# Quantised feed-forward: fp32 rows turned with the rounding constant in them, output norm moved behind the rounding

**Trace summary.** The page is one execution under the profiler, slowest core; times in us unless marked ns, Lnnn a source line. Parts: engine busy times, 40 slices in busy tenths (PEclk is TensorE's granted clock), DMA queues, the critical chain, the costliest instruction groups (busy, mean ns, idle before and its releaser), DMA issues. The chain is left out here.

```text
span 2136.4 us, 61112 instructions
## 1 busy us (share of the span) xinstructions
PE 1842.8 (86%) x21586; PEld 1358.8 (64%) x21586; DVE 1382.4 (65%) x3373; ACT 1011.1 (47%) x2025; POOL 1010.1 (47%) x1077
## 2 busy tenths in 40 slices
PE   7999979997999499948888599999999999984664
PEld 4777758886888377736665367676666767662332
DVE  3777765775877544425555367777777767655998
ACT  2555543442111034425555245555555555534997
POOL 1333331221777524368662245656565655642433
PEclk8999998998999699969999699999999999986766
DMA  6311117993221299643330101010101010001111
GB/s 191 106 35 36 35 35 268 331 330 120 68 52 49 78 297 293 196 131 109 119 97 24 51 26 35 27 36 27 36 27 36 26 38 25 21 9 31 59 59 43
DMA packets 157246, 192.98 MB, mean 90 GB/s; under 512 B 27987, under 2 KB 140758, under 8 KB 157157
## 3 DMA queue, kind: packets, MB, share of 16 engines
q1 hardware_dynamic: 146885, 189.20, 28.3%
q0 software_dynamic: 10272, 2.62, 0.6%
HBM read 140.91 MB, written 77.51 MB: 102 GB/s over the span
## 5 line engine op out<-in xcount | busy, mean ns | idle before, releaser
L3020 DVE TENSOR_REDUCE xa_kq<-xa_A 100x4 f32<-100x1444 f32 x128 | 212.7, 1661 | 157.4 <-PE xa_A L2688 157.4
L2847 ACT ACTIVATE xa_prob<-xa_A 121x1600 f32<-121x1600 f32 x96 | 144.4, 1504 | 232.8 <-PE xa_A L2715 232.8
L2923 POOL TENSOR_TENSOR xa_prob<-xa_prob,xa_exp_bias 121x1600 f32<-121x1600 f32 x64 | 228.6, 3572 | 41.7 <-ACT xa_prob L2847 41.7
L1438 POOL DMA_INDIRECT slot_rows<-rt_x_again,rt_slot_u x150 | 155.2, 1035 | 68.0 <-issue 62.5
L2948 POOL TENSOR_TENSOR xa_o_rstd<-xa_o_var,xa_power 100x1 f32<-100x1 f32 x32 | 17.8, 555 | 238.5 <-DVE xa_o_var L3060 238.5
L2715 PEld LDWEIGHTS xa_A<-xa_q2T,xa_kqT 17*121 17x121 f32 x3072 | 92.3, 184 | 45.7 <-issue 28.3
L2688 PE MATMUL xa_A<-xa_kqT 16*100 16x361 f32 x1024 | 111.7, 506 | 6.5 <-ACT xa_prob L2847 6.3
L1685 POOL DMA_INDIRECT contrib<-ex_y,ex_place_u x64 | 62.2, 973 | 115.9 <-ACT ex_y L1737 103.1
L2715 PE MATMUL xa_A<-xa_q2T,xa_kqT 17*121 17x100 f32 x3072 | 108.5, 279 | 4.8 <-DVE xa_kq L3020 4.2
L2632 PE MATMUL xa_C<-xa_wk,xa_rows_T 128*121 128x256 f32 x384 | 100.9, 400 | 2.0 <-ACT xa_rows_T L2827 2.0
L2632 PE MATMUL xa_C<-xa_wv,xa_rows_T 128*121 128x256 f32 x384 | 101.8, 402 | 0.0
(11 more groups left out here) (355 smaller groups left out, 4970.5 us busy)
## 6 DMA issues: line engine op xcount, KB each, us to landing
ex_w<-in_w13T SPq DMA_DIRECT2D x64, 352.0 KB, 7.9
contrib<-xs_zero SPq DMA_DIRECT2D x30, 640.0 KB
la_rows<-contrib SPq DMA_DIRECT2D x16, 1200.0 KB
xs_ctxT<-in_ctxT SPq DMA_DIRECT2D x32, 512.0 KB
xa_rows_t<-in_ctx SPq DMA_DIRECT2D x96, 121.0 KB
ex_w<-in_w2T SPq DMA_DIRECT2D x64, 176.0 KB
slot_rows<-xs_zero SPq DMA_DIRECT2D x32, 272.0 KB
ex_x_t<-slot_rows SPq DMA_DIRECT2D x64, 136.0 KB, 5.5
```

The lines of the kernel that those rows point to most:

```text
L1438: nc.gpsimd.indirect_dma_start(slot_rows, bass.IndirectOffsetOnAxis(slot_u[:, k, n:n + 1], 0), x_again[:, k, :], None, bounds_check=SLOTS ...
L2847: nc.scalar.activation(prob[:, n, :].rearrange("p (h a) -> p h a", h=HPG), A[:ROWS, :, 0:G * T], ACT.Exp, scale=EXP_SCALE).then_inc(exp_re ...
L2923: nc.gpsimd.tensor_tensor(chunk, chunk, exp_bias[:, n, :].unsqueeze(1).to_broadcast([ROWS, HEADS, T]), ALU.mult).then_inc(biased, 1)
L3020: nc.vector.tensor_reduce(kq[:T, k, NCH, 4 * j:4 * j + 4, DH:DH + 1].rearrange("p h o -> p (h o)"), A[:T, :, 0:src_len], axis=AXIS_X, op=A ...
```

**Timings so far.**

- time, median of 3 runs: 2139.66 us (2136.46 to 2141.44)
- profiled execution, its span: 2138.11 us, 2136.4 us
- busy over the span: PE 86%, DVE 65%, ACT 47%, POOL 47%
- last stage, first TensorE work to end: 1953.6 to 2136.4 us
- 2040 to 2050 us (10 us): PE busy 5.72, DVE 9.39, ACT 8.82 us; granted clock 0.67
- 2070 to 2080 us: PE 6.41, DVE 9.84, ACT 8.86 us; granted clock 0.55
- 2080 to 2090 us: PE 4.94, DVE 9.39, ACT 8.88 us; granted clock 0.84
- 739 to 745 us (another stage): granted clock 0.50
- 750 to 760 us (another stage): granted clock 0.99

**Computes.**

```python
def rmsnorm(x, w):
    v = jnp.mean(jnp.square(x.astype(jnp.float32)), axis=-1, keepdims=True)
    x_hat = x * jax.lax.rsqrt(v + EPS_NORM)
    return (x_hat * w).astype(x.dtype)

def activation_quant(x):
    scale = 127.0 / jnp.clip(jnp.max(jnp.abs(x), axis=-1, keepdims=True), EPS_Q, None)
    return jnp.clip(jnp.round(x * scale), -128, 127) / scale
...
    h = bitlinear(x, norm1_w, w1)
    h = act_scale * jnp.square(jax.nn.relu(h)) + act_bias
    y = bitlinear(h, norm2_w, w2)
    return y
...
x = _layernorm(x + _L1_ffn_ref(x, ...), axis=-1)
```

**Patch.** The two passes that take the constant away and write bf16 (`whole_h`, `whole_x`) are gone. TensorE turns the fp32 rows with the constant still in them, and it is taken away where the turned rows leave PSUM: for the hidden row in ScalarE's copy, as a bias; for x in a copy that moves from ScalarE to VectorE. `hn` and `xn` get two buffers each; the fp32 `TT` fills two banks of PSUM where bf16 filled one, and `Y` goes from two buffers to one. On VectorE, `finish` (output norm) and `residual` stand behind `scale_h` and `scale_x`.

```diff
-        TT = s.ps("TT", [P, FC, P], BF16)
-        TX = s.ps("TX", [P, F], BF16)
-        Y = [s.ps(f"Y{k}", [P, 512]) for k in range(2)]
+        TT = s.ps("TT", [P, FC, P])
+        TX = s.ps("TX", [P, 512])
+        Y = s.ps("Y", [P, 512])
...
                 def turn_x(b):
-                    pe.wait_ge(xi_ready, at(b, 1, 1))
+                    k = b[1] % 2
+                    pe.wait_ge(x_scaled, at(b, 1, 1))
                     pe.wait_ge(xiT_ready, at(b, 1, 0))
                     for c in range(KC):
-                        last = nc.tensor.transpose(TX[:, c * P:(c + 1) * P], xi[:, c * P:(c + 1) * P], identb[:])
+                        last = nc.tensor.transpose(TX[:, c * P:(c + 1) * P], xn[:, k, c * P:(c + 1) * P], ident[:])
...
                 def turn_h(b):
-                    pe.wait_ge(hi_ready, at(b, 1, 1))
+                    k = b[1] % 2
+                    pe.wait_ge(h_scaled, at(b, 1, 1))
                     pe.wait_ge(hiT_ready, at(b, 1, 0))
                     for c in range(FC):
-                        last = nc.tensor.transpose(TT[:, c, :], hi[:, c * P:(c + 1) * P], identb[:])
+                        last = nc.tensor.transpose(TT[:, c, :], hn[:, k, c * P:(c + 1) * P], ident[:])
...
                 def down(b):
-                    k = b[1] % 2
                     pe.wait_ge(hiT_ready, at(b, 1, 1))
-                    pe.wait_ge(r_ready, at(later(b, -2), 1, 1))
+                    pe.wait_ge(r_ready, at(b, 1, 0))
                     for c in range(FC):
-                        last = nc.tensor.matmul(Y[k][:, 0:D], hiT[:, c, :], w2t[:, c, :], start=(c == 0), stop=(c == FC - 1))
+                        last = nc.tensor.matmul(Y[:, 0:D], hiT[:, c, :], w2t[:, c, :], start=(c == 0), stop=(c == FC - 1))
...
-                def copy_x(b):
-                    act.wait_ge(x_turned, at(b, 1, 1))
-                    act.wait_ge(h_done, at(b, 1, 0))
-                    nc.scalar.activation(xiT[:].rearrange("p c t -> p (c t)"), TX[:, 0:KC * P], ACT.Copy).then_inc(xiT_ready, 1)
-
...
-                    nc.scalar.activation(hiT[:].rearrange("p c t -> p (c t)"), TT[:].rearrange("p c t -> p (c t)"), ACT.Copy).then_inc(hiT_ready, 1)
+                    nc.scalar.activation(hiT[:].rearrange("p c t -> p (c t)"), TT[:].rearrange("p c t -> p (c t)"), ACT.Identity,
+                                         bias=minus_round[:, 0:1]).then_inc(hiT_ready, 1)
...
-                def whole_h(b):
-                    dve.wait_ge(h_scaled, at(b, 1, 1))
-                    dve.wait_ge(h_turned, at(b, 1, 0))
-                    nc.vector.tensor_scalar(hi[:], hn[:], ROUND, 127.0, ALU.subtract, ALU.min).then_inc(hi_ready, 1)
-
-                def whole_x(b):
-                    dve.wait_ge(x_scaled, at(b, 1, 1))
-                    dve.wait_ge(x_turned, at(b, 1, 0))
-                    nc.vector.tensor_scalar(xi[:], xn[:], ROUND, 127.0, ALU.subtract, ALU.min).then_inc(xi_ready, 1)
...
+                def copy_x(b):
+                    dve.wait_ge(x_turned, at(b, 1, 1))
+                    dve.wait_ge(h_done, at(b, 1, 0))
+                    nc.vector.tensor_scalar(xiT[:].rearrange("p c t -> p (c t)"), TX[:, 0:KC * P], ROUND, 127.0, ALU.subtract, ALU.min).then_inc(xiT_ready, 1)
...
                         max_x(later(b, 3))
-                    if has(-2):
-                        finish(later(b, -2))
                     if has(0) or has(3):
                         scales(b, has)
-                    if has(-1):
-                        residual(later(b, -1), other)
                     if has(0):
                         scale_h(b)
                     if has(3):
                         scale_x(later(b, 3))
-                    if has(0):
-                        whole_h(b)
+                    if has(-2):
+                        finish(later(b, -2))
+                    if has(-1):
+                        residual(later(b, -1), other)
                     if has(3):
-                        whole_x(later(b, 3))
+                        copy_x(later(b, 3))
                     if has(-1):
                         moments(later(b, -1))
```

More of the change, by code:

```diff
@@ L3124, in bit_ffn @@
         ident = held.ident
-        identb = s.sb("identb", [P, P], BF16)
+        minus_round = s.sb("minus_round", [P, 1])
         x_t = s.sb("x_t", [P, 2, D])
@@ L3134, in bit_ffn @@
         eps = s.sb("eps", [P, 3])
-        xn = s.sb("xn", [P, D])
-        xi = s.sb("xi", [P, D], BF16)
+        xn = s.sb("xn", [P, 2, D])
         xiT = s.sb("xiT", [P, KC, P], BF16)
@@ L3142, in bit_ffn @@
         h = s.sb("h", [P, 2, F])
-        hn = s.sb("hn", [P, F])
-        hi = s.sb("hi", [P, F], BF16)
+        hn = s.sb("hn", [P, 2, F])
         hiT = s.sb("hiT", [P, FC, P], BF16)
@@ L3164, in bit_ffn @@
         xn_ready, hn_ready, x_max, h_max, scale_ready = (s.sem(n) for n in ("xn_ready", "hn_ready", "x_max", "h_max", "scale_ready"))
-        x_scaled, h_scaled, xi_ready, hi_ready = (s.sem(n) for n in ("x_scaled", "h_scaled", "xi_ready", "hi_ready"))
+        x_scaled, h_scaled = (s.sem(n) for n in ("x_scaled", "h_scaled"))
         x_turned, xiT_ready, h_done = (s.sem(n) for n in ("x_turned", "xiT_ready", "h_done"))
@@ L3321, in _ @@
             def _(act):
-                for sem in (x_squared, relu_done, h_squared, h_summed, h_ready, xiT_ready, hiT_ready):
+                for sem in (x_squared, relu_done, h_squared, h_summed, h_ready, hiT_ready):
                     act.sem_inc(sem, LEAD)
@@ L3380, in body @@
                         copy_h(b)
-                    if has(3):
-                        copy_x(later(b, 3))
                 periods(act, NT, FIRST, LAST, REACH, body)
@@ L3387, in _ @@
             def _(dve):
-                for sem in (xn_ready, hn_ready, x_max, h_max, x_scaled, h_scaled, xi_ready, hi_ready, r_ready, o_stats_ready, o_mv_ready, out_ready):
+                for sem in (xn_ready, hn_ready, x_max, h_max, x_scaled, h_scaled, xiT_ready, r_ready, o_stats_ready, o_mv_ready, out_ready):
                     dve.sem_inc(sem, LEAD)
@@ L3391, in _ @@
                     dve.sem_inc(sem, LEAD - 3)
-                nc.vector.tensor_copy(identb[:], ident[:]).then_inc(const_ready, 1)
+                nc.vector.memset(minus_round[:], -ROUND).then_inc(const_ready, 1)
                 nc.vector.tensor_scalar(a_root[:], a_s[:], 1.0 / F ** 0.5, None, ALU.mult).then_inc(const_ready, 1)
@@ L3398, in norm_h @@
                     dve.wait_ge(rms_ready, at(later(b, -1), 1, 1))
-                    dve.wait_ge(hi_ready, at(b, 1, 0))
-                    nc.vector.scalar_tensor_tensor(hn[:], h[:, k, :], rms[:, slot, 0:1], n2[:], ALU.mult, ALU.mult).then_inc(hn_ready, 1)
+                    dve.wait_ge(h_turned, at(b, 1, -1))
+                    nc.vector.scalar_tensor_tensor(hn[:, k, :], h[:, k, :], rms[:, slot, 0:1], n2[:], ALU.mult, ALU.mult).then_inc(hn_ready, 1)
                 def norm_x(b, slot):
@@ L3405, in norm_x @@
                     dve.wait_ge(rms_ready, at(later(b, -4), 1, 1))
-                    dve.wait_ge(xi_ready, at(b, 1, 0))
-                    nc.vector.scalar_tensor_tensor(xn[:], x_t[:, k, :], rms[:, slot, 1:2], n1[:], ALU.mult, ALU.mult).then_inc(xn_ready, 1)
+                    dve.wait_ge(x_turned, at(b, 1, -1))
+                    nc.vector.scalar_tensor_tensor(xn[:, k, :], x_t[:, k, :], rms[:, slot, 1:2], n1[:], ALU.mult, ALU.mult).then_inc(xn_ready, 1)
                 def max_h(b):
+                    k = b[1] % 2
                     dve.wait_ge(hn_ready, at(b, 1, 1))
-                    nc.vector.tensor_reduce(amax[:, 0:1], hn[:], axis=AXIS_X, op=ALU.max, apply_absolute_value=True).then_inc(h_max, 1)
+                    nc.vector.tensor_reduce(amax[:, 0:1], hn[:, k, :], axis=AXIS_X, op=ALU.max, apply_absolute_value=True).then_inc(h_max, 1)
                 def max_x(b):
+                    k = b[1] % 2
                     dve.wait_ge(xn_ready, at(b, 1, 1))
-                    nc.vector.tensor_reduce(amax[:, 1:2], xn[:], axis=AXIS_X, op=ALU.max, apply_absolute_value=True).then_inc(x_max, 1)
+                    nc.vector.tensor_reduce(amax[:, 1:2], xn[:, k, :], axis=AXIS_X, op=ALU.max, apply_absolute_value=True).then_inc(x_max, 1)
                 def scales(b, has):
@@ L3434, in scale_h @@
                 def scale_h(b):
+                    k = b[1] % 2
                     dve.wait_ge(scale_ready, at(b, 1, 1))
-                    nc.vector.tensor_scalar(hn[:], hn[:], ascale[:, 0:1], ROUND, ALU.mult, ALU.add).then_inc(h_scaled, 1)
+                    nc.vector.tensor_scalar(hn[:, k, :], hn[:, k, :], ascale[:, 0:1], ROUND, ALU.mult, ALU.add).then_inc(h_scaled, 1)
                 def scale_x(b):
+                    k = b[1] % 2
                     dve.wait_ge(scale_ready, at(later(b, -3), 1, 1))
-                    nc.vector.tensor_scalar(xn[:], xn[:], ascale[:, 1:2], ROUND, ALU.mult, ALU.add).then_inc(x_scaled, 1)
-                def whole_h(b):
```

(14 more changed lines are left out.)

**Estimate beforehand.** The prediction took VectorE to set the pace in the last stage, with a new wait for turned x: +9 us over 22 rounds, less about 3 us at the end, sum +6 us, giving 2146 us, range 2131 to 2158.

**Outcome.** The kernel now needs 0.54% more time.

| | changed kernel | kernel before |
|---|---|---|
| median | 2150.03 us (2141.78 to 2155.65, 11 runs) | 2137.24 us (2133.07 to 2142.13, 12 runs) |
| ratio | 1.0054, 95% interval 1.0037 to 1.0071 | |
| profiled span | 2144.2 us | 2136.4 us |

A forecast was written before the change was run, and what follows sets the result against it.

The forecast's parts named there:

- a sum of 6 us: Whole kernel: +9 us over 22 rounds of the last stage, less about 3 us won back at the end.
- VectorE's wait for turned x: Last stage, before VectorE's copy of x: new wait of about 0.45 us at full clock, 1.85 us at half.
- VectorE sets the pace before the change: Last stage, some 22 full rounds of about 6.8 us: VectorE waited only 3.9 us ahead of its norm over 18.
- fp32 transposes, 1.3 us for ten at full clock and 2.7 at half: TensorE, each last-stage round: fp32 transposes cost 0.11 or 0.25 us apiece, by the granted clock.
- VectorE's own work falls from 6.5 to 6.1 us: Last-stage round: integer passes (0.69 and about 0.2 us) leave VectorE, copy of turned x (estimated 0.3 us) joins.
- Rounds of 6.6 and 8.0 us, 60% at full clock: Last stage: 7.15 us a round, 0.4 us more than before the change, +9 us over 22 rounds.
- The last rounds and the drain win back 3 us: End of the kernel: the rounds without x, and the drain, win back about 3 us.
- The second loop, through ScalarE, no longer binds: Last stage: row rounding, turning, ScalarE's copy, relu and squares, next norm; shorter by about 1.7 us on VectorE.
- The strongest way to the other side: Last stage: extra TensorE work holds clock high, rounds 6.5 us, kernel near 2131 us; chance 0.27 faster by over 0.2%.

**Why the prediction was right, and where its sizes were off.**

The change was forecast to be slower, with a chance of 0.55 and by a sum of 6 us, 0.3%. It is slower, by 12.8 us (2150.0 us for 2137.2), twice that. The main cause of the loss is VectorE's wait for turned x, and this was the forecast's main term. In 18 rounds of the stage the changed kernel takes 11.63 us more, and VectorE waits 11.7 us for the last transposes of x. With x turned ahead of the hidden row, and all else kept, that wait vanished and the kernel took 2137.9 us. With bf16 transposes in the same structure (integers lost, steps and counts kept) it took 2132.0 us.

- *VectorE sets the pace before the change.* Right: its rounds took 6.55 and 6.97 us by turns with hardly a wait. The idle 0.46 us in every second round I had read as part of a tight loop through ScalarE, following the releaser that the profile named. After the change ScalarE is done early and 0.48 us are still there, now without a releaser: it goes with the turn of VectorE's instruction loop, which holds two rounds (last section). The rounds did not alternate between the two levels of the clock either, as the forecast had it: from the third on they took 6.55 and 6.97 us by turns but for the last, whether the eight transposes ran at full clock (14 of 20 rounds) or at half (6 of 20).
- *fp32 transposes, 1.3 us for ten at full clock and 2.7 at half.* Right at full: from 2079.84 us to the end of the last at 2081.14. At half 2.4 us.
- *The wait for turned x: 0.45 us at full clock, 1.85 at half.* The mechanism was right and the size too large: 0.20 and 0.36 us at full, 1.28 and 1.46 at half. VectorE had more of its own to do in between, 1.29 us from the start of x's scaling to the end of the residual and not 0.9. Two hand-overs that the forecast did not name, from the scaling to the first transpose and from the last transpose to the copy, took 0.14 and 0.13 us.
- *VectorE's own work falls from 6.5 to 6.1 us.* This step failed. It stayed: 6.86 us less the wait of 0.36 are 6.50 us. The forecast's own terms, 0.69 and 0.2 us out and 0.3 in, would even give 5.9 and not 6.1. The passes taken out were worth 0.80 us of start-to-start time (0.60 and 0.20). Put in were 0.35 for the copy from fp32 PSUM, 0.17 ahead of the scales, 0.23 between finish and residual and 0.07 behind the residual, 0.82 in all. I had summed durations as if every step fitted the next. With the order alone changed, on the kernel before, it took 2145.2 us for 2136.9: the gaps are real. They were not the cause of the 12.8 us, though: putting finish back in the changed kernel left it at 2150.8 us, because the time only went into the wait.
- *Rounds of 6.6 and 8.0 us, 60% at full clock.* Measured: about 6.87 and 7.25 us in 14 of 20, about 7.95 and 8.33 us in the other six, where the wait was long. That the sum came out near, 7.37 us a round against 7.15 forecast, is partly luck: VectorE's own work was put too low and the wait too high.
- *The last rounds and the drain win back 3 us.* About 0.6 us: 24.43 + 11.4 us before, 23.55 + 11.7 after. This and the rounds make up most of the distance from 6 us to 12.8.
- *The second loop, through ScalarE, no longer binds.* Right: ScalarE waited 21.1 us in 16 rounds for the turned hidden row, and VectorE did not wait for ScalarE in those rounds.
- *The strongest way to the other side, the clock held high in nearly every round.* It did not happen: granted 0.70 over the 20 rounds before and 0.70 after, although TensorE was busy for 97.5 of 147.4 us after and for 82.3 of 135.0 before. What sets the clock these runs do not show, see the last section.

**What to carry to other kernels.**

A pass that is moved "into" a copy is only saved where the engine that loses it does not have to wait for the copy's source. When work on an engine in fixed order is taken out or moved, count start to start and not durations: ask for each step whether its new neighbour must wait for it, and whether there is enough independent work between a hand-over to another engine and the step that takes it back. Where one engine serves two rows, the row that someone waits for goes first: here that order alone gave back the whole loss.

**What the hardware showed that I had not expected.**

- **Dependent neighbours on VectorE.** Behind a step of 256 columns (0.41 us) one that need not wait for it starts after 0.32 to 0.33 us; one that waits for its semaphore, to read what it wrote or to overwrite what it read, starts after 0.50 to 0.54 us. The Trainium skill, "VectorE: DVE Perf Modes", section "The DRAIN you can't avoid", reports eight copies that took the same time with a semaphore after each and with one after the last only. The trace does not agree for these steps: 0.2 us a pair. Two such pairs a round cost 8 us of the kernel where the order alone was changed.
- **PSUM type and copy.** VectorE's copy of 128x256 to bf16 took 285 ns out of bf16 PSUM and 417 to 425 ns out of fp32; ScalarE's of 128x1024 took 1017 ns as Copy out of bf16 PSUM, and as Identity with a bias 1113 ns out of fp32 and 1114 out of bf16: there the type of the source made no difference.
- **The turn of the loop.** VectorE's instruction loop holds two rounds. Wherever it turns from one pass to the next, in all eight profiles, a pause of 0.46 to 0.60 us stands in front of the norm and the loop's branch lies inside it (at 2082.6 us in the first row below); the other rounds, but for the first two, have 0.1 us or less there. The profile names a releaser as it finds one. In the kernel before, and in the changed one, where ScalarE had been done for 2.6 us:

```profile
2083.12 1.28 DVE L3400 SCALAR_TENSOR_TENSOR bf_hn<-bf_h,bf_rms,bf_n 128x1024 f32<-128x1024 f32 x1 [0.46 <-ACT bf_h L3359]
...
2075.32 1.28 DVE L3393 SCALAR_TENSOR_TENSOR bf_hn<-bf_h,bf_rms,bf_n 128x1024 f32<-128x1024 f32 x1 [0.48 <-issue]
```

- **The clock follows arrangement.** Windows row of the run with x turned first, over its 20 rounds:

```profile
1970.04:2104.26 134.22, 84.83 (x440) 54.67 (x440) 120.75 (x274) 119.23 (x160) 49.00 (x99) 0.80 0.18 55
```

The same TensorE instructions as in the changed kernel, a lower busy share (63% against 66%), and yet 0.80 granted against 0.70; 0.82 with the copy of x back on ScalarE. It shows in the whole kernel too: 0.919 to 0.927 in ten runs with x first, 0.910 to 0.921 in thirteen of the changed kernel. What in the arrangement does it, these runs do not show. The loss of the changed kernel does not hang on it: the run with bf16 transposes lost the wait at 0.69 granted, and with x turned first VectorE copied without a wait in rounds at half clock too (x turned in 0.69 us from 2025.24 us, copied at 2026.05).
